# Causal attention on eight cores: the diagonal mask moved from TensorE to VectorE, ones rows filled by GpSimd, and the order of work planned anew

## The edit

Four things are changed. The identity-times-mask product ahead of each diagonal chunk is gone; instead VectorE adds the mask (float32, in SBUF, zeros in front of the masked 256 columns) to the scores and takes the maximum in one instruction, which also writes the sum back to the bank. The rows of ones beside the keys are filled by four GpSimd fills rather than by one DMA. The ranks of the scheduler are replaced by one number for each kind of task and each group. Its model now counts a changeover of TensorE between products with 32 output rows and the others, charges 0.02 us for each pv and sums task in place of 0.14, and may pass over a small wait (REACH) for a better rank; some tail steps of VectorE are modelled as excluding GpSimd. The order of every engine follows from that.

```diff
--- before.py
+++ after.py
@@ -34,7 +34,7 @@
 HG = NG // HALVES
 GNN_EPS = 1e-5
 FFN_EPS = 1e-8
-NEG = -1e30
+NEG, LOWEST = -1e30, -3e38
 SCALE = float(D) ** 0.5
...
 
 
 RANKS = {
-    "chunk": (-2.15, -0.0), "cmax": (2.25, 0), "scores": (1.08, 0.0), "exp": (-14.27, 0.0), "pv": (16.62, 2.29),
-    "add_pair": (31.21, 0), "sums": (-2.13, 0.0), "turn_max": (6.8, 7.27), "max_rows": (-22.35, -0.0),
-    "row_max": (2.5, 0), "edge": (10.55, 9.34), "acc": (11.25, 3.46), "turn": (10.88, 4.82), "base": (-4.83, 0.0),
-    "values": (5.63, 0), "logits": (10.71, 6.26), "chain": (-8.2, 0), "col_sum": (-15.92, 12.89),
+    "warm": (9.0, 9.0, 9.0, 9.0), "key_ones": (27.59, 74.53, -55.64, -10.1), "masks": (1.0, 1.0, 1.0, 1.0),
+    "stats1": (-32.07, 37.61, -53.17, -31.73), "rstd": (24.04, 27.88, 40.34, -38.42),
...
+    "acc": (44.53, 56.96, 53.34, 62.09), "edge": (22.54, 65.28, 8.0, -22.79), "col_sum": (76.66, -18.85, -30.05, 6.75),
+    "chunk": (-14.04, 22.61, 6.91, -33.21), "cmax": (-26.29, 2.49, 27.51, 16.35),
+    "row_max": (12.31, -9.39, 37.41, -44.31), "turn_max": (11.33, 40.81, 35.35, 7.15),
+    "max_rows": (72.84, 33.82, 43.86, -33.56), "scores": (48.03, 35.48, 20.59, -42.71),
...
+    "out_exp": (30.96, -28.92, 48.45, -5.46), "result": (13.15, 31.1, 20.69, 71.03),
+    "store": (-41.16, 55.01, 51.71, -15.46), "turn_over": (64.31, -15.81, 22.12, -30.61),
...
-
-def query_group(name):
+REACH = {"PE": 0.0, "ACT": 0.33, "DVE": 0.0, "POOL": 0.11}
+TAIL = ("own_back", "logits", "mix_turn", "gate_shift", "gate_exp", "shared", "centred1", "square1", "var1", "rstd1", "normed1", "fx_turn", "fxT", "nonzero", "fc1", "hidden", "hidden_m", "fc2", "fc_out", "back", "centred2", "square2", "var2", "rstd2", "normed2", "out_turn", "foutT", "fout", "out_logits", "out_shift", "out_exp", "result", "store")
...
-def rank_of(name, rank):
-    if name[0] in CHAIN:
-        return RANKS["chain"][0]
-    first, more = RANKS.get(name[0], (rank, 0.0))
-    return first + more * query_group(name)
...
+def rank_of(name):
+    kind = name[0] + "_x1" if name[0] in ("rstd", "refine") and name[1] >= NG else name[0]
+    return RANKS[kind][group_of(name)]
 
...
-    add(("key_ones",), "SP", 0.0, [("rest_w",)], rank=0.6)
+    for h in range(NH):
+        add(("key_ones", h), "POOL", 1.9, [("key_ones", h - 1)] if h else [], shared=True)
     add(("masks",), "ACT", 0.43, [("rest_w",)])
...
-            add(("col_sum", g, q), "PE", (4 * GW if q > g else 3 * GW, 0.15), after, rank=1)
+            add(("col_sum", g, q), "PE", (4 * GW if q > g else 3 * GW, 0.02), after)
...
-            add(("chunk", i), "PE", (cols + QK * more, 0.02 + 0.03 * more), after, claim="ANY", rank=3 + g)
-            add(("cmax", i), "DVE", 0.17 + 0.00104 * cols, [("chunk", i)], free=("chunk", i), rank=1.5)
+            add(("chunk", i), "PE", (cols, 0.03), after, claim="ANY")
+            add(("cmax", i), "DVE", 0.17 + 0.1 * more + 0.00104 * cols, [("chunk", i)], free=("chunk", i))
         for hp in range(2):
...
-        add(("pv", t), "PE", (4 * n, 0.14), after, claim="O" if k == 0 else None, rank=3.5 + g)
+        add(("pv", t), "PE", (4 * n, 0.02), after, claim="O" if k == 0 else None)
...
-            add(("sums", p), "PE", (4 * n, 0.14), after, rank=3.4 + g)
+            add(("sums", p), "PE", (4 * n, 0.02), after)
...
 IDLE, KEEP, LEAD = 0.5, 0.1, 0.12
+STRIPED, TO_STRIPS, TO_WHOLE = ("pv", "sums", "col_sum"), 0.19, 0.13
 
...
             if shared and holder not in (None, on):
                 start = max(start, port)
-            if best is None or (start, rank) < best[0]:
-                best = (start, rank), name, bank
+            turn = 0.0
+            if on == "PE" and (name[0] in STRIPED) != striped:
+                turn, rank = TO_WHOLE if striped else TO_STRIPS, rank + RANKS["turn_over"][0]
+            key = (max(start, clock[on] + REACH.get(on, 0.0)), rank, start)
+            if best is None or key < best[0]:
+                best = key, name, bank, max(start, clock[on] + turn)
         if best is None:
...
+        _, name, bank, start = best
         del ready[name]
...
         if on == "PE":
-            clock[on] = pe.run(start, *us)
+            clock[on], striped = pe.run(start, *us), name[0] in STRIPED
         elif on == "SP":
...
                     sp.dma_start(pack[:, PACK_FIRST:PACK_W], a["weights"][:, PACK_FIRST:PACK_W]).then_inc(rest_w_in, 16)
                     sp.dma_start(masks[:], a["token_masks"]).then_inc(masks_in, 16)
-                elif kind == "key_ones":
-                    sp.wait_ge(const_steps, 6)
-                    sp.dma_start(keys[KR:KR + 4, :, :].bitcast(F32).rearrange("r h (b c) -> r (h b) c", c=P),
-                                 ones[KR:KR + 4, :].unsqueeze(1).to_broadcast([4, NH * NT, P])).then_inc(key_ones_in, 16)
                 elif kind == "block":
...
                 kind = name[0]
-                if kind == "bias":
+                if kind == "key_ones":
+                    h = name[1]
+                    pool.memset(keys[KR:KR + 4, h, :].bitcast(F32), 1.0).then_inc(s["key_ones"], 1)
+                    pool.wait_ge(s["key_ones"], h + 1)
+                elif kind == "bias":
...
                     dve.wait_ge(s["chunk"], nth("chunk", i))
-                    dve.reduce_max(chunk_max[:, g, 2 * h + half, c:c + 1], bank_of("chunk", i)[:, 0:cols], AX
-                                   ).then_inc(s["cmax"], 1)
+                    scores, top = bank_of("chunk", i)[:, 0:cols], chunk_max[:, g, 2 * h + half, c:c + 1]
+                    if c < g:
+                        dve.reduce_max(top, scores, AX).then_inc(s["cmax"], 1)
+                    else:
+                        dve.wait_ge(masks_in, 16)
+                        dve.tensor_tensor_reduce(out=scores, in0=scores, in1=masks[:, OT + GW - cols:OT + GW], scale=1.0,
+                                                 scalar=LOWEST, op0=ALU.add, op1=ALU.max, accum_out=top).then_inc(s["cmax"], 1)
                 elif kind == "row_max":
...
                     pe.wait_ge(s["lo_q"], nth("lo_q", g, h))
                     pe.wait_ge(s["lo_k"], nth("lo_k", c, h))
-                    if c == g:
-                        pe.matmul(bank[:, cols - QK:cols], ident_bf[:], masks_bf[:, OT:OT + QK], start=True, stop=False,
-                                  skip_group_check=True)
                     pe.matmul(bank[:, 0:cols], queries[0:KR, g, h, 2 * half:2 * half + 2].rearrange("r i e q -> r (i e q)"),
-                              keys[0:KR, h, GW * c:GW * c + cols], start=c < g, stop=True, skip_group_check=True
+                              keys[0:KR, h, GW * c:GW * c + cols], start=True, stop=True
                               ).then_inc(s["chunk"], 1)
                 elif kind == "turn_max":
                     g, hp = name[1:]
...
-                    pe.wait_ge(key_ones_in, 16)
+                    pe.wait_ge(s["masks"], 1)
+                    pe.wait_ge(s["key_ones"], NH)
                     if k >= GT * g:
...
-    return np.concatenate([by_key, by_own], axis=1).astype(np.float32)
+    return np.concatenate([by_key, np.zeros((P, GW - QK)), by_own], axis=1).astype(np.float32)
 
```

More of the change, by code:

```diff
@@ L93, in query_group @@
-def query_group(name):
+    "warm": (9.0, 9.0, 9.0, 9.0), "key_ones": (27.59, 74.53, -55.64, -10.1), "masks": (1.0, 1.0, 1.0, 1.0),
+    "stats1": (-32.07, 37.61, -53.17, -31.73), "rstd": (24.04, 27.88, 40.34, -38.42),
+    "refine": (-36.81, -7.04, -17.69, -18.87), "xn": (58.87, 60.55, 65.43, 47.66),
+    "xn_b": (-25.75, 46.87, -57.36, 12.11), "bias": (33.76, -5.28, 26.66, -18.52), "turn": (8.23, -2.76, 4.76, -35.12),
+    "xnT": (-42.5, -57.26, -14.25, 14.92), "zero": (-8.13, 9.97, 27.54, 41.01), "cols": (-8.02, -27.61, -3.1, -63.5),
@@ new lines @@
+    "edge_sum": (4.74, -8.56, -6.26, -18.34), "nbr": (49.93, 43.88, -20.69, 78.71),
+    "base": (-2.65, 30.09, -6.68, 16.48), "edge_w": (57.15, 13.74, 4.61, 28.85), "group": (5.84, -5.53, 5.34, 61.03),
[3 rows of a table added]
+    "features": (-6.1, 8.83, 51.52, -53.95), "sxT": (24.39, -22.91, -0.87, 41.62),
+    "keys": (30.6, -54.59, 51.55, -24.14), "queries": (-6.97, -3.2, 35.55, 30.98),
+    "hi_k": (-6.54, 32.73, 41.48, -38.53), "lo_k": (66.23, -15.29, 9.83, 39.11), "hi_q": (-6.87, -33.17, 22.99, 18.62),
+    "lo_q": (12.25, 10.23, 40.05, -14.19), "values": (3.78, 44.4, -42.02, 57.51), "v": (24.05, -0.89, 4.04, 8.75),
@@ new lines @@
+    "sums": (50.55, 56.36, -2.61, 20.93), "heads": (22.37, 15.64, -36.88, 55.51),
+    "row_sums": (-28.58, -24.46, -37.84, -28.31), "logits": (51.15, 31.56, 27.56, 70.27),
+    "mix_turn": (-0.93, 19.12, 3.74, -65.91), "gate_shift": (-44.09, -2.25, 15.51, -18.86),
+    "gate_exp": (-9.16, 51.83, 10.5, 23.0), "shared": (29.25, 55.6, 25.3, 31.98),
[3 rows of a table added]
+    "fxT": (68.28, 9.55, 26.47, -1.83), "nonzero": (4.52, -4.25, 22.1, -0.2), "fc1": (42.1, 29.06, -16.25, 88.64),
+    "hidden": (41.11, -13.64, 57.89, 5.3), "hidden_m": (32.87, 56.56, -5.05, 39.81),
```

(95 more changed lines are left out.)

56 lines of the change are left out of this document (21 added, 35 removed), and 9 rows, old and new, of the table RANKS.

## The program it belongs to

```python
x = x + gnn(layernorm(x), adj, adj, weight, bias)   # adj @ x, and row sums of adj * adj.T
sx = layernorm(x) @ hl_w + hl_b                     # 4 heads of 32
scores = q @ k.T * d ** 0.5 + causal                # causal: 0 or -inf
att = softmax(scores); qkv = att @ v                # for 4 experts of each head
x = x + tail(qkv, gates, fc1, fc2, fgate)           # gates, layer norms, two 32x32 layers
```

## Where the time went without the edit

| | |
|---|---|
| median of 3 runs | 244.96 us (244.94 to 248.7) |
| the profiled execution | 245.74 us, span of its slowest core 243.9 us |
| spans of the 8 cores | 240.5 to 243.9 us |
| busy: TensorE, VectorE, ScalarE, GpSimd | 219.4, 157.4, 105.3, 46.2 us |
| row maxima by TENSOR_REDUCE on bank_S (L708) | 35, mean 624 ns |
| edge sums by one fused multiply and sum (L659) | 40, mean 636 ns |
| exponentials on bank_S (L933) | 28, mean 530 ns |
| additions of probabilities on GpSimd (L607) | 20, mean 1930 ns |

### One profiled run, no edit

How to read it: one execution, slowest core, us unless ns; L and a number is a source line. 1 busy time by engine, 2 the same in 40 slices (tenths; PEclk the granted TensorE clock), 3 DMA queues, 4 the chain that set the end, 5 groups by cost and what they waited for, 6 DMA issues and landing times.

```text
span 243.9 us, 4003 instructions; the slowest of 8 cores (240.5 to 243.9 us)
## 1 busy us (share of the span) xinstructions
PE 219.4 (90%) x1345; PEld 118.7 (49%) x1345; DVE 157.4 (65%) x436; ACT 105.3 (43%) x232; POOL 46.2 (19%) x36
## 2 busy tenths in 40 slices
PE   6679999849999969999999799999999949999882
PEld 2244426314366435576547466556665525456330
DVE  2558763742789359683977979888856661574734
ACT  2313201311934492354923479654523815750121
POOL 2042200000000000000000433454423253761000
PEclk9858999997999997999999999999986967999998
DMA  6999999999999959600000000000000000000000
GB/s 176 258 304 319 331 326 265 273 210 288 340 262 327 314 142 248 226 24 3 0 1 0 19 0 3 1 3 0 0 3 0 3 0 1 3 3 13 0 0 11
DMA packets 12552, 28.66 MB, mean 117 GB/s; under 512 B 1396, under 2 KB 4084, under 8 KB 12532
## 3 DMA queue, kind: packets, MB, share of 16 engines
q1 hardware_dynamic: 12532, 28.40, 39.3%
HBM read 28.01 MB, written 0.26 MB: 116 GB/s over the span
## 4 chain that ended last, share of the span: by engine, by line
PE 58%; DMA 23%; DVE 11%; ACT 3%; issue 3%; SPq 2%; POOLq 0%; DVEq 0%; ACTq 0%
DMA strips<-adj_rows 19%; PE bank_A L1012 14%; PE bank_O L1125 7%; DMA pack<-weights 4%; PE bank_O L1134 4%; PE bank_S L1091 3%; PE bank_S L1112 3%; PE bank_E L1112 2%; PE bank_A L1112 2%; PE bank_A L1091 2%; PE bank_E L1026 2%; DVE newton L629 1%; PE bank_M L998 1%; DVE newton L628 1%; PE bank_M L1112 1%
## 5 line engine op out<-in xcount | busy, mean ns | idle before, releaser
L1012 PE MATMUL bank_A<-blocks,xn 128*128 128x512 f32 x128 | 65.2, 639 | 4.0 <-DMA blocks<-adj_turned 4.0
L607 POOL TENSOR_TENSOR probs<-probs 128x1024 f32<-128x1024 f32 (+2 forms) x20 | 38.5, 1930 | 150.6 <-PE bank_O L1125 132.5
L659 DVE CUSTOM_DVE_ANT_0 strips<-strips,blocks 128x512 f32<-128x512 f32 (+3 forms) x40 | 24.7, 636 | 21.9 <-DMA strips<-adj_rows 18.6
L1012 PEld LDWEIGHTS bank_A<-blocks,xn 128*128 128x128 f32 x128 | 24.1, 202 | 27.8 <-issue 19.5
L708 DVE TENSOR_REDUCE chunk_max<-bank_S 128x1 f32<-128x512 f32 (+1 forms) x35 | 21.6, 624 | 8.7 <-PE bank_S L1091 8.5
L1125 PE MATMUL bank_O<-probs,v_all 128*32 128x256 f32 (+3 forms) x320 | 24.6, 379 | 0.5 <-ACT row_sums L920 0.5
L933 ACT ACTIVATE probs<-bank_S 128x512 f32<-128x512 f32 (+3 forms) x28 | 14.7, 530 | 13.1 <-PE bank_S L1112 10.0
L902 ACT ACTIVATE keys<-bank_S 32x512 fp32r<-32x512 f32 x24 | 14.1, 588 | 12.2 <-PE bank_S L1063 11.9
L1091 PE MATMUL bank_S<-keys,queries 96*128 96x512 f32 (+1 forms) x35 | 16.6, 474 | 0.0
L933 ACT ACTIVATE probs<-bank_E 128x512 f32<-128x512 f32 (+3 forms) x19 | 9.6, 506 | 16.1 <-PE bank_E L1112 16.0
L933 ACT ACTIVATE probs<-bank_A 128x512 f32<-128x512 f32 (+3 forms) x23 | 12.4, 541 | 6.4 <-PE bank_A L1112 4.0
(11 more groups left out here) (223 smaller groups left out, 363.7 us busy)
## 6 DMA issues: line engine op xcount, KB each, us to landing
blocks<-adj_turned SPq DMA_DIRECT2D x32, 512.0 KB, 13.4
strips<-adj_rows SPq DMA_DIRECT2D x28, 256.0 KB, 13.9
x<-x_tokens SPq DMA_DIRECT2D x4, 256.0 KB, 8.4
strips<-adj_rows SPq DMA_DIRECT2D x4, 192.0 KB, 14.1
pack<-weights SPq DMA_DIRECT2D x1, 653.5 KB, 17.3
strips<-adj_rows SPq DMA_DIRECT2D x4, 128.0 KB, 14.4
pack<-weights SPq DMA_DIRECT2D x1, 320.0 KB, 10.0
strips<-adj_rows SPq DMA_DIRECT2D x4, 64.0 KB, 14.1
```

The lines of the kernel that those rows point to most:

```text
L607: pool.tensor_tensor(total, total, more, ALU.add).then_inc(s["add_pair"], 1)
L659: dve.tensor_tensor_reduce(out=strip, in0=strip, in1=blocks[:, n % BLOCK_RING, j % BLOCK_TILES, cols], scale=1.0, scalar=0.0, op0=ALU.mult ...
L1012: last = pe.matmul(bank[:], xn[:, first + j, :], blocks[:, n % BLOCK_RING, j, :], start=i == 0 and j == 0, stop=i == BLOCKS - 1 and j == B ...
```

## On the chip

Change in run time: -3.3%.

The changed kernel takes 236.71 us (236.28 to 238.28, 4 runs) against 245.11 us before: a ratio of 0.9671, 95% interval 0.9614 to 0.9729. By that ratio it is 8.1 us faster, by the two medians 8.4. The forecast was 237.5 us, in a range of 232.5 to 243. Ratios, and times of the slowest core in the experiments, leave out executions in a slower state of the chip, in which the cores of one die take longer at a lower granted clock.

A forecast was written before the change was run, and what follows sets the result against it. TensorE was taken to set the pace from about 100 to 220 us, adjacency loads before: 245.0 - 3 (masks) - 5 (changeovers) + 0.5 (maxima) + 0.5 (fills) - 0.5 (tail) = 237.5 us, range 232.5 to 243.

The forecast's parts named there:

- The bound: Whole kernel: TensorE paces about 100 to 220 us, adjacency loads before; the change hardly shortens loads or the last 20 us.
- Changeovers: TensorE, value and sum products against whole-array products: some 15 merged visits at about 0.33 us each, 5 us gained.
- Masks: TensorE: 32 mask products removed at 0.12 us each, 3.8 us in all, some 3 us in the busy stretch.
- VectorE's side: VectorE's diagonal maxima: about 0.1 us more each, 3 us over 32, of which 0.5 us reaches the end.
- The fills: GpSimd's early fills of the ones: 0.5 us more cost.
- The tail: VectorE tail step that stood 2.33 us beside a GpSimd addition: may be better placed, 0.5 us gained.
- The rival: VectorE's masked maxima stall beside GpSimd's additions, 16 at 1.5 us more: about 252 us; slower by over 2% given 0.06.
- The sum: Whole kernel, all terms added: 245.0 - 3 - 5 + 0.5 + 0.5 - 0.5 = 237.5 us.

The follow-up runs named there:

- order of the front: Changed kernel, with work its plan ends by the last adjacency product put in the relative order of before: 236.4 us in one execution, median core 231.9 us.

## Looking back

### Why the total was right, and which of its steps were not

**The outcome.** The kernel went from 245.1 to 236.7 us, and 237.5 had been forecast. The main cause is the new order of work. With the ones filled by GpSimd and the mask in VectorE's maximum, but every engine in its old order, the ratio to before was 0.9878; with the new order it is 0.9671. On the median of the eight cores' spans (the median core, below) that is 7.5 of 10.7 us. The clock does not explain it: its mean over all cores and executions was 0.960 in the old order and 0.963 in the new. The second cause is the DMA of ones that is gone, worth about 3 us; the mask's move comes last, with 0.4 us in the old order and 1.3 to 2.0 in the new one, where the difference is counted in the 7.5. That the slowest core came out within 1 us of the forecast is luck in part: the forecast was 7.5 us less, the median core gained 10.7, and the slowest only some 8, as the clock set the cores further apart: from 180 to 215 us the eight cores had 0.80 to 0.90 of full speed before, and after it 0.77 on the slowest and 1.00 on the shortest.

**The bound, right but for one clause.** The forecast said that TensorE paces the kernel from 100 to 220 us, that the adjacency loads do before, and that the change hardly shortens the loads or the last 20 us. Moving 15 products within TensorE's order, with no work added, cost 3.1 to 3.4 us on the median core, 2.2 of it behind the loads. The last stretch stayed: from the last sum products to the end it is some 23.5 us before and after. The stretch of the loads did not: taking one DMA out of it made the kernel 2.8 us faster.

**Changeovers, right in kind, too large in size.** The forecast took 15 merged visits to the products with 32 output rows at 0.33 us each, 5 us. The plan merged 12 in the attention (49 visits to 37). Splitting visits again, 37 to 51, cost 3.1 to 3.4 us, of which 1.1 us stand ahead of the first visit; it is 0.22 to 0.25 us each with that and 0.16 without. By that, as an estimate, the 12 merges are worth 1.9 to 2.9 us. A quarter to a half of the 0.33 us between starts did not reach the end; why, no run shows. The Trainium skill, TensorEngine Tiling, section Key Properties, says that a change of tiling mode drains TensorE. The traces agree in kind: 0.57 us for a set in front of a whole-array product, 0.45 in front of another set.

**Masks, too large.** The forecast took 3 of 3.8 us. With the mask products alone put back into the changed kernel it was 1.3 to 2.0 us slower on the median core. In the old order, taking them out had brought 0.4 us, which is not clear of the scatter. This fits that an order laid out around those products gives their time back elsewhere, and that their removal pays more where the order is planned again; the scatter of the executions, 2.7 us with the mask products put back, leaves the size of it open. VectorE's side was sized a little low, 0.1 us each: 0.69 us for 512 columns, as the plain maximum takes, plus a median of 0.14 us to read out the result.

**The fills, wrong in sign.** The forecast priced the move of the ones from a DMA to GpSimd at 0.5 us lost, and looked only at GpSimd. It never asked what the DMA cost. That DMA wrote 128 KB into four partitions, in the middle of loads that the kernel waits for; on the slowest core the loads fell from 309 to 140 GB/s for 6 us, three engines stood idle, and TensorE's clock was granted at 0.72 of full speed. The fills alone made the kernel before 2.8 us faster on the median core (3.4 us on the slowest), and the DMA put back into the changed kernel cost 3.4 to 3.7 us on the median core and 1.7 us on the slowest. GpSimd's side of it was small as forecast: in the old order the first adjacency product starts 1.0 us later.

**The tail, no gain shown.** The forecast gained 0.5 us by placing a small VectorE step better that had stood 2.33 us beside a GpSimd addition. In the changed kernel such a step still takes up to 2.01 us. In the old order with fills and mask, TensorE's longest wait from 170 to 215 us is 3.1 us for the normed rows behind that step (seven of the eight cores); in the new order none is longer than 2.0 us, but there are more of them: 4.4 us in all against 3.9 on core 0, and 3.6 to 4.5 against 3.6 to 4.3 over the cores that have them. The waits of core 0 with the old order, and of the changed kernel:

```profile
PE bank_M L1158 <- DVE normed L787: 3.1, 1, 3.1
PE bank_O L1127 <- ACT row_sums L926: 0.6, 1, 0.6
PE bank_E L1114 <- issue: 0.2, 1, 0.2
```

```profile
PE bank_O L1166 <- ACT probs L978: 2.3, 2, 2.0
PE bank_A L1209 <- DVE normed L826: 1.0, 1, 1.0
PE bank_S L1206 <- DVE fc_out L839: 0.6, 1, 0.6
PE bank_O L1166 <- ACT row_sums L965: 0.5, 1, 0.5
```

**The rival, refuted.** It was feared that the masked maxima, which read SBUF, stall beside GpSimd's additions as that small tail step did (2.33 us), which would have given 252 us. (The forecast does not add that figure up: its 16 x 1.5 = 24 us on 237.5, less the 7 us of slack that it names, give 254.5.) The longest took 700 ns, with 11 of the 32 on each core overlapping an addition. The Trainium skill, SBUF — State Buffer, section SBUF: two separate sides, says that VectorE meets GpSimd's lock when it has two SBUF inputs or runs a two-port mode; the masked maximum has one input in PSUM, and the trace agrees.

**The sum.** The forecast's minus 8 us for masks and changeovers was 3 to 5 too much; its plus 0.5 for the fills was 3 to 4 off the other way. These two errors met by luck. Another pair met as well: the new order gained more on the median core than the sum had in it, and the slowest core got less of it. What is measured singly in the changed kernel, on the median core: fills 3.4 to 3.7, visits 1.9 to 2.9 (an estimate), masks 1.3 to 2.0, order of the front 0.7 to 1.4 us, together 7.3 to 10.0 of 10.7 us. The remaining 0.7 to 3.4 us were not isolated. They belong to the new order, but the tail's waits, which did not get shorter in sum, do not show them.

### What to carry to other kernels

When a transfer is removed, look at what the other transfers did while it ran: a high DMA share with few GB/s, and engines idle beside it, is its price, whatever its size in KB. A saving on the pacing engine inside a fixed, planned order may be worth less than after the order is planned again (0.4 against 1.3 to 2.0 us here), so test both halves. And where the metric is the slowest core of eight equal ones, read causes from the median core as well: putting the DMA back cost 3.4 to 3.7 us there, where the slowest core showed 1.7. It is no sharp tool either, as it varied by up to 2.7 us between executions of one kernel; differences of 1 us need more executions than were made here.

### What was not expected of the hardware

A copy of 128 KB from SBUF to four partitions of SBUF, in 512-byte pieces, held the loads at 122 to 214 GB/s for 6 us (eight cores) while the DMA share stood at 1.00 to 1.11. From 52 to 64 us the loads moved 0.7 MB less than with the fills by GpSimd (median of the cores), some five times the copy's own bytes. The loads did not only queue behind the copy: by the packet records of the trace, a load packet of 2 KB took 326 to 358 ns from 52 to 55 us (median, on six of the eight cores), against 84 ns from 46 to 52 us, and 84 ns in both stretches with the fills. The Trainium skill, DMA: Bandwidth & Descriptors, section Back-pressure in remote DMA, says of copies between cores that a saturated destination port clogs the path back to the source engines and holds up their other queues; whether that is what happened here, in a copy inside a core, no run shows, since neither the size of the pieces nor the partitions were varied.
